# Expert slots of a perceiver layer: each half added to the output on its own copy, and the last wait moved to SyncE

### What does this kernel compute?

```python
def _L0_ffn_ref(x, gate_w, gate_b, bias, w1, b1, w2, b2):
    # x is (2048, 512) after flattening; 8 experts, top 2, hidden width 352
    scores = xf @ gate_w.T + gate_b + bias
    top_scores, top_idx = jax.lax.top_k(scores, TOP_K)
    gates = jax.nn.softmax(top_scores, axis=-1)
    comb = jnp.sum(jax.nn.one_hot(top_idx, E) * gates[..., None], axis=1)
    h = jax.nn.silu(jnp.einsum('td,ehd->teh', xf, w1) + b1)
    y = jnp.einsum('teh,edh->ted', h, w2) + b2
    out = jnp.einsum('ted,te->td', y, comb)
...
x = x + _L0_ffn_ref(_layernorm(x, axis=-1), ...)
```

### What does the change do?

Each of the two DMAs of a slot's `scatter` waits for the copy of its own half, instead of both waiting for the copy of the second half. The wait for the adds of the slot before stays in front of the first DMA. The wait for the adds of the last slot is taken from the end of GpSimd's program and put at the end of SyncE's.

```diff
@@ experts, sync
                 sp.wait_ge(dump_ready, 16)
+                sp.wait_ge(scattered, 16 * H * SLOTS)
...
@@ experts, gpsimd
                 def scatter(j):
-                    pool.wait_ge(y_taken, H * (j + 1))
-                    if j >= 1:
-                        pool.wait_ge(scattered, 16 * H * j)
                     for t in range(H):
                         at = H * j + t
+                        pool.wait_ge(y_taken, at + 1)
+                        if j >= 1 and t == 0:
+                            pool.wait_ge(scattered, 16 * H * j)
                         pool.indirect_dma_start(
...
                 scatter(SLOTS - 1)
-                pool.wait_ge(scattered, 16 * H * SLOTS)
```

### What does the profiler show before the change?

The page is one execution under the profiler, slowest core; times in us unless marked ns, Lnnn a source line. Parts: engine busy times, 40 slices in busy tenths (PEclk is TensorE's granted clock), DMA queues, the critical chain, the costliest instruction groups (busy, mean ns, idle before and its releaser), DMA issues. The chain is left out here.

```text
span 2482.3 us, 43627 instructions
## 1 busy us (share of the span) xinstructions
PE 2322.3 (94%) x13811; PEld 1999.6 (81%) x13811; DVE 1548.3 (62%) x3993; ACT 1156.6 (47%) x2266; POOL 1110.5 (45%) x961
## 2 busy tenths in 40 slices
PE   7999969999999999999999999799998997758997
PEld 5888858888888888888888888688887886657996
DVE  6555545666666666666666666664444665666764
ACT  4333324555555555555555555543332444214664
POOL 3444435665666566656665666300001111124775
PEclk9999989999999999999999999899998998868998
DMA  4334341222222222222222222475541000643665
GB/s 151 120 118 126 111 154 61 90 77 77 92 87 77 77 96 83 77 82 97 77 77 86 93 77 77 134 206 147 138 129 60 2 1 1 224 137 80 113 115 84
DMA packets 212744, 242.67 MB, mean 98 GB/s; under 512 B 11200, under 2 KB 162752, under 8 KB 211392
## 3 DMA queue, kind: packets, MB, share of 16 engines
q1 hardware_dynamic: 202368, 217.59, 27.8%
q0 software_dynamic: 10304, 24.12, 5.5%
HBM read 153.39 MB, written 88.28 MB: 97 GB/s over the span
## 5 line engine op out<-in xcount | busy, mean ns | idle before, releaser
L907 DVE TENSOR_REDUCE a_k_ms<-a_k_sq 128x4 f32<-128x512 f32 x512 | 344.3, 683 | 137.3 <-ACT a_k_sq L837 135.6
L837 ACT ACTIVATE a_k_sq<-a_ps_keys 128x512 f32<-128x512 f32 x516 | 307.6, 596 | 255.3 <-PE a_ps_keys L23 200.8
L21 PE MATMUL a_ps_keys<-a_wk_hi,a_ctx_t_hi 128*128 128x512 f32 x1024 | 411.6, 402 | 4.6 <-ACT a_k_sq L837 4.6
L23 PE MATMUL a_ps_keys<-a_wk_hi,a_ctx_t_lo 128*128 128x512 f32 x1024 | 406.0, 396 | 0.0
L22 PE MATMUL a_ps_keys<-a_wk_lo,a_ctx_t_hi 128*128 128x512 f32 x1024 | 404.3, 395 | 0.0
L1064 POOL TENSOR_TENSOR a_k_rstd<-a_k_var,all_minus_half 128x16 f32<-128x16 f32 x128 | 372.0, 2906 | 10.4
L1043 POOL TENSOR_TENSOR a_q_lo<-a_q_in,a_q_hi 128x1024 fp32r<-128x1024 f32 x64 | 161.3, 2520 | 260.3 <-DVE a_q_hi L951 260.3
L23 PEld LDWEIGHTS a_ps_keys<-a_wk_hi,a_ctx_t_lo 128*128 128x128 f32 x1024 | 192.9, 188 | 46.0
L21 PEld LDWEIGHTS a_ps_keys<-a_wk_hi,a_ctx_t_hi 128*128 128x128 f32 x1024 | 193.0, 189 | 45.8 <-issue 5.0
L22 PEld LDWEIGHTS a_ps_keys<-a_wk_lo,a_ctx_t_hi 128*128 128x128 f32 x1024 | 194.1, 190 | 40.1
L849 ACT ACTIVATE kept_x_res<-a_ps_turn 128x512 f32<-128x512 f32 x128 | 74.9, 585 | 237.3 <-PE a_ps_turn L810 237.3
(11 more groups left out here) (308 smaller groups left out, 6589.2 us busy)
## 6 DMA issues: line engine op xcount, KB each, us to landing
scores_scratch<-q_staged SPq DMA_DIRECT2D x64, 512.0 KB, 4.1
a_q_in<-scores_scratch SPq DMA_DIRECT2D x64, 512.0 KB, 3.4
values_scratch<-kept_x_res SPq DMA_DIRECT2D x64, 512.0 KB, 2.9
ahead_u_in<-values_scratch SPq DMA_DIRECT2D x64, 512.0 KB, 5.2
a_ctx_t_in<-in_ctx_t SPq DMA_DIRECT2D x64, 258.0 KB, 3.5
a_rows_in<-in_ctx_rows SPq DMA_DIRECT2D x64, 256.0 KB, 3.2
all_raw<-in_experts SPq DMA_DIRECT2D x8, 1473.5 KB
q_x_in<-in_x SPq DMA_DIRECT2D x8, 512.0 KB, 5.5
```

Of the source, the lines that this page charges most:

```text
L21: pe.matmul(out, left_hi, right_hi, start=first, stop=False)
L23: return pe.matmul(out, left_lo, right_hi, start=False, stop=last)
L837: act.activation(k_sq[place][:, :], ps_keys[place][:, :], ACT.Square, scale=float(P) ** -0.5).then_inc(keys_squared, 1)
L907: dve.tensor_reduce(out, k_sq[place][:, :].rearrange("p (h d) -> p h d", h=4), AX_X, ALU.add).then_inc(keys_summed, 1)
```

### How long did it take before?

| what | value |
|---|---|
| median of 3 runs | 2479.71 us |
| the profiled execution's own time | 2483.98 us |
| its span in the profile | 2482.3 us |
| TensorE busy over the span | 2322.3 us (94%) |
| GpSimd busy over the span | 1110.5 us (45%) |
| adds to the output: DMA issues on GpSimd | 46, 93.3 us in sum, 2029 ns mean |
| GpSimd idle before them | 63.7 us, of which 52.7 us until the copy by ScalarE |

### Did it help?

Run time stayed within half a per cent, down by 0.14%.

| | before | after |
|---|---|---|
| median of 22 runs each, taken side by side | 2480.56 us | 2477.43 us |
| lowest and highest | 2478.15, 2484.22 us | 2474.60, 2479.72 us |
| the profiled execution's own time | 2483.98 us | 2474.60 us |
| its span | 2482.3 us | 2472.9 us |

The ratio is 0.9986, 95% interval 0.9980 to 0.9993: 3.5 us less, between 1.7 and 5.0. The two profiled executions differ by 9.4 us, and most of that is not the change. The experts stage began at 2202.2 us in the one and at 2197.4 in the other, after stages that the change does not touch. (The stage takes the last 280 us of the span; the 220 us given ahead are about what lies behind its first copy.) So the two traces are compared within the stage only.

A forecast was written before the change was run, and what follows sets the result against it. The prediction took TensorE to bound the middle of the experts stage, and the chain of copies, adds and landings its end. From 2479.7 us it took 1.86 + 0.5, about 2.4 us: 2477.3 us, range 2474.9 to 2479.9.

The forecast's parts named there:

- TensorE sets the pace, so earlier adds shorten nothing in the 23 slots.: Middle of the experts stage: TensorE is always busy and nothing on its path waits for the adds; earlier issue saves nothing.
- The second-last slot's first add can start on its own copy, and its second 1.86 us earlier.: Stage's end: first add starts about 2460.3, second at 2462.42 instead of 2464.28; all that follows comes 1.86 us earlier.
- the change can count only at the end: Experts stage: a gain is possible only where the chain of waits leaves TensorE, at the last two slots; 1.86 us there.
- A waiter that answers sooner saves some 0.5 us.: Final wait moved to SyncE: it could save part of GpSimd's 0.76 us from landing to next issue, an estimated 0.5 us.
- The strongest way to the other side: issues that take longer while adds are in flight.: Last three issues: each takes 1 us more than 1.56 us, giving about 2480.5 us; no separate chance given.

### Why the prediction came out right, and where a step of it did not

The prediction was 2477.3 us and the kernel took 2477.43 us; no change beyond 0.2% was forecast, and the ratio is 0.9986 (0.9980 to 0.9993). That the two times agree within 0.2 us is partly luck: the forecast was 2479.71 less 2.4 us, while side by side the kernel before took 2480.56 and the change 3.1 us less. The cause of the outcome is two savings in the tail, from the end of ScalarE's last copy to the end of the span, which was 15.96 us before and 13.01 after. The last issue comes 1.93 us earlier because each half is added on its own copy, and the end follows the last issue 1.02 us sooner because GpSimd enters its closing DRAIN while the last adds are still in flight. With the halves split and the wait left on GpSimd the tail was 14.06 us, with the wait alone moved 15.21. Some 0.2 us of the 2.95 is that single adds landed faster in the one trace than in the other; the two savings without that are 1.86 and 0.9 us, where the forecast added up 1.86 and 0.5.

*TensorE sets the pace, so earlier adds shorten nothing in the 23 slots.* Right as to pace: from ScalarE's first copy to its last one it took 199.48 us before and 199.23 after, though the 46 issues of adds fell from 93.3 to 73.5 us of GpSimd's time.

*The second-last slot's first add can start on its own copy, and its second 1.86 us earlier.* Right in size: that second add came 2.14 us behind its copy before and 0.28 after, 1.86 us less. But the step left out a second wait that ended at the same moment. Before the change the add at 2462.42 was released by the copy of the second half (done at 2462.14, 0.28 us ahead), as the profile says. The slot before, however, had its second add issued at 2455.96, and it landed 5.7 us later (timeline, and the answer for that one instruction):

```profile
2455.96 2.56 POOL L2510 DMA_INDIRECT out_x<-e_rows_room,e_added_to  x1 [0.30 <-issue]
```

```profile
DMA to landing us min/median/max: 5.7/5.7/5.7
```

That is 2461.7, and about 0.75 us pass from a landing to the next issue, which makes 2462.4 too. So by itself the second-last slot's first add could not have started at 2460.3, and the claim that the change can count only at the end was wrong as put. With the second-last slot alone split, nothing of the 1.86 us was saved; with the slot ahead of it split as well, 1.67 us were. After the full change the adds of the slot before had landed at 2447.66 + 4.8 = 2452.5, ahead of the copy at 2453.58. The earlier slots' splits shorten next to nothing by themselves, but the last slots need the landing that they bring forward.

*A waiter that answers sooner saves some 0.5 us.* Right in direction, with the wrong mechanism, and too small: 0.9 us was saved. SyncE answered the landing no sooner: it went on at 2468.3 us, within 0.1 us of the landing, and so had GpSimd before (2476.8 for a landing at 2476.75). What was saved is that GpSimd's way into its drain and the first part of the drain's 4.48 us now pass while the last adds are still in flight: the drain ended 4.7 us behind the last landing when GpSimd waited, and 3.8 us behind it whenever SyncE waited (five kernels). Most of the drain is still on the path: entered at 2461.7, it lasted 10.3 us and ended only behind the adds.

*The strongest way to the other side: issues that take longer while adds are in flight.* It did not come: the last four issues took 1.56 us each, and the mean of all fell from 2029 to 1597 ns. The issues above 2 us are those that began during a subtraction on VectorE (below), not those with an add in flight. (The forecast's 2477.3 and 1 us more on each of three issues make 2480.3 us, not 2480.5.)

Of the 9.4 us between the two profiled executions, 4.8 us had come before the experts stage began and 1.4 us between its begin and the first copy, in code that was the same. Whoever had read the spans alone would have credited the change with three times what it brought.

### What carries over to other kernels?

Where a chain of ordered transfers ends a kernel, look for a second wait that ends at the same time as the one that the profile names: the previous add's start, its 5.7 us to the landing and about 0.75 us more came within 0.1 us of the add that the profile put down to the copy, and splitting one slot alone gave nothing. A wait at the very end belongs on an engine whose own closing work is short (SyncE's drain took 7 ns, GpSimd's 4477): with the wait on SyncE 0.9 us of GpSimd's close passed before the last landing. The other 3.8 us of the drain did not. For a change of 0.1% compare the traces from the last common event, here the end of the last copy, and not by their spans.

### What did the runs show of the hardware?

The issue of one of these adds on GpSimd, 1.56 to 1.63 us by itself, is held up by the subtraction of VectorE that makes `e_w_lo`, where that is already running, and not where it begins during the issue. In the kernel before, the 21 adds that began while it ran took 2.34 to 2.56 us and ended 1.43 to 1.47 us behind its end; the 25 others took 1.56 to 1.63, though it began during 21 of them. In the middle of the stage the subtraction runs first and the add takes 2.54 us:

```profile
2390.64 1.76 DVE L2445 TENSOR_TENSOR e_w_lo<-all_raw,e_w_hi 128x1536 fp32r<-128x1536 f32 x1 [2.55 <-ACT e_w_hi L2374]
2391.31 2.54 POOL L2510 DMA_INDIRECT out_x<-e_rows_room,e_added_to  x1 [0.30 <-issue]
```

With only the 21st and 22nd slot split, the 21st slot's second add starts 0.34 us ahead of the subtraction and takes 1.56:

```profile
2453.41 1.56 POOL L2514 DMA_INDIRECT out_x<-e_rows_room,e_added_to  x1 [0.30 <-issue]
2453.75 1.76 DVE L2446 TENSOR_TENSOR e_w_lo<-all_raw,e_w_hi 128x1536 fp32r<-128x1536 f32 x1 [2.69 <-ACT e_w_hi L2375]
```

The change moved the adds out of the subtraction's way and the gathers into it. The groups of the experts stage show the exchange (busy us, mean ns of one, idle before), before and then after:

```profile
L2510 POOL DMA_INDIRECT out_x<-e_rows_room,e_added_to x46 | 93.3, 2029 | 63.7 <-ACT e_rows_room L2398 52.7 <-issue 7.0 <-DMA out_x<-e_rows_room,e_added_to 4.0
L2499 POOL DMA_INDIRECT e_rows_room<-x_rows,e_taken_from x46 | 57.1, 1242 | 35.4 <-DVE e_taken_from L2222 14.6 <-issue 13.1 <-PE e_ps_x L2316 7.7
```

```profile
L2500 POOL DMA_INDIRECT e_rows_room<-x_rows,e_taken_from x46 | 84.3, 1832 | 36.3 <-DVE e_taken_from L2222 14.6 <-issue 13.1 <-PE e_ps_x L2317 8.6
L2511 POOL DMA_INDIRECT out_x<-e_rows_room,e_added_to x46 | 73.5, 1597 | 52.0 <-ACT e_rows_room L2399 47.7 <-DMA out_x<-e_rows_room,e_added_to 4.0 <-issue 0.3
```

GpSimd's busy time fell by 19.8 us on the adds and rose by 27.2 on the gathers, and TensorE's pace in the stage did not suffer (199.48 us from first to last copy before, 199.23 after). The Trainium skill, SBUF — State Buffer, section "SBUF: two separate sides", says that VectorE and GpSimd share a pair of ports under an exclusive lock, that an operation of VectorE with two inputs in SBUF takes it against an operation of GpSimd that reads SBUF, and that whichever starts first keeps it for the whole instruction. The issues agree with that; the subtraction took 1.76 us either way, so no run here shows VectorE being held in turn.

GpSimd's drain at the end of a stage took 0.04 to 1.37 us in the six stages before, and 4.48 us in this one, whose adds and gathers go by indirect DMA, even with nothing in flight for 6.3 us. Entered with adds in flight it ended 3.8 us behind the last landing, in five kernels of five. What it does in that time, and whether the indirect DMAs are why it is longer, no run here shows.
